# Two attention and mixture layers on 8 cores: the last prototype stage in two parts, on tiles of its own

## The chip, the cores and the metric

The kernel runs on 8 cores of one Trainium2 chip. Each core has two of the 16 sequences, of 512 tokens and 128 channels, and works through the whole network for them; the cores exchange nothing. The time is the device time of the slowest core in microseconds (us). Before the change it is 434.93 us, the median of 3 runs (434.34 to 435.11).

## What is computed

Four blocks follow one another on the residual `x`, each on the layer-normalised input and added to it: dense causal attention with a low-rank key and value, a gated mixture of 8 experts, windowed attention (16 heads), and the prototype layer. The change touches the last one alone. For one token (a vector `xf` of 128 channels) it is:

```python
d2 = x2 + p2[None, :] - 2.0 * (xf @ prototypes.T)      # 32 prototypes
w = softmax(-sqrt(max(d2, 0)) / t)
topw, topi = top_k(w, 2); topw = topw / sum(topw)
for tslot in range(2):
    h = einsum('nri,ni->nr', B[idx], xf)                # rank 16
    y = einsum('nor,nr->no', A[idx], h) + bias[idx]
    out = out + wt * y
```

The kernel does not gather. It projects each token on all 32 x 16 rank vectors at once (a product with 512 columns), multiplies the result by a weight that is zero but for the two nearest prototypes, transposes it, and multiplies by all of `A`.

## The kernel before, in words

A core's sequence is called image b (0 or 1); it has four tiles k of 128 tokens. TensorE, VectorE (DVE), ScalarE (ACT) and GpSimd (POOL) each run one list of instructions in the order in which the code issues it, and wait for one another by semaphores; an instruction that waits holds up all that stands behind it on its engine.

The last part of the program is `Local`, the windowed attention, in 19 steps (0 to 18) of 16 slots. In step s TensorE makes the scores of pair s of windows, transposes the probabilities of pair s-1 (L2122, line 2122 of the kernel), multiplies them by the values (`attend`, L2140 and L2142) and, for each fourth window, projects out one tile of 128 tokens (`out`, L2157 and L2159: 17 fp32 products). A work list, the "side", is spread over the same slots: `side.tick()` issues the next pieces of another stage after each slot. From step 10 on the side holds the 64 ticks of the prototype stage of image 0 (`proto`, use 2).

The prototype stage of image 1 (use 3, `LAST`) needs the outputs of the last local steps. Before the change it runs behind step 18, when all else is done, with its own order (`ProtoLast`). Its steps, and the names that the text uses for them:

- statistics of a tile's rows (`bn_stats`, L119), sums, mean and variance (L127 to L144) on DVE; the power -1/2 on POOL (`rstd`, L157); the normalised tile `xn` (L168) on DVE
- transposition of `xn` (L177), copy by ACT (L182), the cross products with the prototypes (L704, L707, "cross"); the squared norm of each row by ACT (L615)
- the selection on DVE: nearness (L551), the two largest (L556), membership, rank, key, largest keys (L572), the pair (L575, L576), then the two weights (L579 to L596, with a square root on POOL, L654, and an exponential on ACT, L635)
- for each tile: "down", the product with 512 columns (L664, 2 rows in the trace); "weigh" (`proto_hw`, L514) on DVE; "turn", four transpositions (L677); the copy back by ACT (L642); "up", the bias (L684) and four products (L687, or L694 for image 0); the addition to `x` (L607) on DVE; the store by DMA

For image 0 there are two free PSUM banks, called side. All four tiles' down products use the first of them, so down of tile k+1 waits until DVE has weighed tile k:

```python
if k and use != self.LAST:
    pe.wait_ge(self.hw_done.sem, self.hw_done.at(use, k))
```

`keep_warm` (L50) issues products of the identity with itself whose results nobody reads; the last stage has six of them, 12 rows of the trace, ahead of the transposed weights (L716).

Of the kernel before, what the change touches and what calls it, by code (L numbers as in the profile page):

```python
# [18 lines left out]
P = 128  # L19
# [54 lines left out]

class Side:
# [24 lines left out]
class Norm:  # L100


    def __init__(self, nc, sb, m, tag):
        self.nc, self.m = nc, m
        self.st = sb(tag + "_bn", [P, NT, 6])
        self.sums = sb(tag + "_sums", [P, 4, NT])
        self.mean = sb(tag + "_mean", [P, NT])
        self.var_eps = sb(tag + "_var_eps", [P, NT])
        self.rstd = sb(tag + "_rstd", [P, NT])
        self.xn = sb(tag + "_xn", [P, NT, D])  # L110
        s = lambda name: Signal(nc, tag + "_" + name)
        self.bn_done, self.sums_done, self.diff_done = s("bn_partials"), s("sums"), s("square_of_difference")
        self.stats_done, self.rstd_done = s("mean_var"), s("rstd")
        self.xn_done, self.turned, self.out = s("xn"), s("xn_transposed"), s("xnT")

    def vector_partials(self, u, b, ks):
# [3 lines left out]
        if k == NT - 1:  # L120
            last.then_inc(self.bn_done.sem, 1)

    def vector_sums(self, dve, u):

        nc = self.nc
        dve.wait_ge(self.bn_done.sem, self.bn_done.at(u))
# [3 lines left out]
                                       ALU.add, ALU.add).then_inc(self.sums_done.sem, 1)  # L130

    def vector_mean(self, dve, u):

        nc = self.nc
        dve.wait_ge(self.sums_done.sem, self.sums_done.at(u))
        nc.vector.tensor_scalar(self.mean[:, :], self.sums[:, 0, :], 0.5, None, ALU.mult)
        nc.vector.scalar_tensor_tensor(self.sums[:, 3, :], self.sums[:, 1, :], 0.25, self.sums[:, 1, :],
                                       ALU.mult, ALU.mult).then_inc(self.diff_done.sem, 1)

    def vector_var(self, dve, u):  # L140

        nc = self.nc
        dve.wait_ge(self.diff_done.sem, self.diff_done.at(u))
# [301 lines left out]
class ProtoLast:  # L445
    WEIGH_AT, DOWN_AT, TURN_AT, BACK_AT, UP_AT = (44, 45, 46, 47), (36, 36, 36, 36), (45, 46, 48, 50), (45, 46, 47, 48), (47, 49, 51, 52)
    WARM = 6


class Proto:  # L450
# [5 lines left out]
    LAST = 2 * NB - 1  # L456
    WEIGH_AT, DOWN_AT, TURN_AT, BACK_AT, UP_AT = (42, 48, 52, 56), (36, 46, 48, 54), (47, 50, 55, 57), (45, 60, 62, 63), (56, 58, 61, 62)

    def __init__(self, nc, sb, m):
# [23 lines left out]
        self.last_o, self.last_done = s("last_up", NT), s("last_x_added", NT)  # L483
        self.near, self.two, self.keys = s("nearness", NT), s("two_largest", NT), s("two_largest_keys", NT)
        self.top = Chain(nc, "proto_nearest_steps", 9)

    def down_bank(self, use, k):
        return self.m.main[k] if use == self.LAST else self.m.side[0]

    def on(self, use):  # L490

        return ProtoLast if use == self.LAST else self

    def norm_bank(self, use):
        return self.m.main[0] if use == self.LAST else self.m.side[0]

    def last_up_bank(self, k):
        return self.m.main[k][:, 0:D]

    def turn_bank(self, use, k):  # L500
        return self.m.main[NT + k % 2] if use == self.LAST else self.m.side[1]

    def vector(self, dve):
# [5 lines left out]
        def weigh(use, k):  # L509
# [4 lines left out]
            nc.vector.tensor_tensor(self.hw[:, k % 2], self.down_bank(use, k).rearrange("p (n r) -> p n r", r=RANK),  # L514
# [7 lines left out]
        def tick(use, b, t):  # L522
            if t == 0:
                if use and use != self.LAST:
# [3 lines left out]
                norm.vector_partials(use, b, (NT - 1,) if use == self.LAST else (0, 1))  # L528
            elif t == 1:
                if use != self.LAST:  # L530
                    norm.vector_partials(use, b, (2, 3))
# [6 lines left out]
            elif t in (9, 10):  # L538
                norm.vector_apply(dve, use, b, ((0, 1), (2, 3))[t - 9])
                if t == 10 and use == self.LAST:  # L540

                    add(use - 1, b - 1)
# [54 lines left out]
            elif t in self.on(use).WEIGH_AT:  # L597
                if t == self.on(use).WEIGH_AT[0]:
                    dve.wait_ge(self.w_done.sem, self.w_done.at(use))
                weigh(use, self.on(use).WEIGH_AT.index(t))  # L600
            elif t == 63 and use < self.LAST - 1:
                add(use, b)
            elif t == 63 and use == self.LAST:
                for k in range(NT):
                    dve.wait_ge(self.last_o.sem, k + 1)
                    xk = m.x[:, b * NT + k, :]
                    nc.vector.tensor_tensor(xk, xk, self.last_up_bank(k), ALU.add).then_inc(self.last_done.sem, 1)  # L607
        return tick

    def scalar(self, act):  # L610
# [9 lines left out]
        def tick(use, b, t):  # L620
            if t in (11, 12) and use != self.LAST:
                act.wait_ge(self.norm.xn_done.sem, self.norm.xn_done.at(use))
                square(use, ((0, 1), (2, 3))[t - 11])
            elif t == 14:
                if use == self.LAST:
                    act.wait_ge(self.norm.xn_done.sem, self.norm.xn_done.at(use))

                    act.wait_ge(self.o.sem, self.o.at(use - 1))
                    square(use, (0,))
                self.norm.scalar(act, use, self.norm_bank(use), self.xnT[:, :])  # L630
                if use == self.LAST:
                    square(use, (1, 2, 3))
# [6 lines left out]
            elif t in self.on(use).BACK_AT:  # L639
                k = self.on(use).BACK_AT.index(t)  # L640
                act.wait_ge(self.ht.sem, self.ht.at(use, k + 1))
                nc.scalar.copy(self.hwT[:, :, k * P:(k + 1) * P],  # L642
                               self.turn_bank(use, k).rearrange("p (c t) -> p c t", t=P)).then_inc(self.ht_sb.sem, 1)
# [13 lines left out]
    def tensor(self, pe):  # L657
        nc, m, norm = self.nc, self.m, self.norm

        def down(use, k):  # L660
            if k and use != self.LAST:

                pe.wait_ge(self.hw_done.sem, self.hw_done.at(use, k))
            nc.tensor.matmul(self.down_bank(use, k), self.xnT[:, k * P:(k + 1) * P], m.BT[:, :, :].rearrange("p c r -> p (c r)"),  # L664
                             start=True, stop=True).then_inc(self.h.sem, 1)

        def turn(use, k):
            pe.wait_ge(self.hw_done.sem, self.hw_done.at(use, k + 1))
            free = k - 1 if use == self.LAST else k
            if free > 0:  # L670

                pe.wait_ge(self.ht_sb.sem, self.ht_sb.at(use, free))
            elif k == 0 and use != self.LAST:
                pe.wait_ge(self.wt_sb.sem, self.wt_sb.at(use))
            flat = self.hw[:, k % 2].rearrange("p n r -> p (n r)")
            for q in range(NR // P):
                last = nc.tensor.transpose(self.turn_bank(use, k)[:, q * P:(q + 1) * P], flat[:, q * P:(q + 1) * P], m.ident[:, :])  # L677
            last.then_inc(self.ht.sem, 1)

        def last_up(k):  # L680
            if k == 0:
                pe.wait_ge(self.wt_sb.sem, self.wt_sb.at(self.LAST))
            pe.wait_ge(self.hw_done.sem, self.hw_done.at(self.LAST, k + 1))
            nc.tensor.matmul(self.last_up_bank(k), self.wT[:, :], m.proto_b[:, k, :], start=True, stop=False, skip_group_check=True)  # L684
            pe.wait_ge(self.ht_sb.sem, self.ht_sb.at(self.LAST, k + 1))
            for q in range(NR // P):
                last = nc.tensor.matmul(self.last_up_bank(k), self.hwT[:, q, k * P:(k + 1) * P], m.AT[:, q, :],  # L687
                                        start=False, stop=(q == NR // P - 1), skip_group_check=True)
            last.then_inc(self.last_o.sem, 1)
# [9 lines left out]
        def tick(use, b, t):  # L699
            if t == 12:  # L700
                norm.tensor(pe, use, self.norm_bank(use))
# [8 lines left out]
            elif t == 43:  # L710
                if use == self.LAST:

                    pe.wait_ge(self.done.sem, self.done.at(use - 1))
                    keep_warm(nc, m, m.side[0], ProtoLast.WARM)
# [3 lines left out]
            for k in range(NT):  # L718
                if t == self.on(use).TURN_AT[k]:
                    turn(use, k)  # L720
                if t == (self.on(use).DOWN_AT[0] if use == self.LAST else self.on(use).DOWN_AT[k]):
                    down(use, k)
            if t == self.on(use).UP_AT[0] and use != self.LAST:
# [6 lines left out]
            for k in range(NT):  # L730
                if t == self.on(use).UP_AT[k]:
                    last_up(k) if use == self.LAST else up(use, k)
        return tick

# [952 lines left out]
class Local:  # L1687
# [17 lines left out]
    SIDE = (86, 136)  # L1705

# [141 lines left out]
    def side_steps(self, side, s):  # L1848
        if s == self.NORM_STATS[0]:
            side.finish()  # L1850
        if s == self.AFTER:
            side.start(self.m.after_local[0], self.SIDE[1])

    def pool(self, pool, side):
# [14 lines left out]
        self.norm.pool_rstd(pool, 0)  # L1869
        add_bias(0)  # L1870
        side.tick(NC + 1)
        for s in range(self.STEPS):
            self.side_steps(side, s)
            for slot in range(self.SLOTS):
# [5 lines left out]
                if (s, slot) == self.NORM_COPY:  # L1880
                    add_bias(1)
                side.tick()
        side.finish()
        side.start(m.after_local[1], 1)
        side.finish()

    def vector(self, dve, side):
# [34 lines left out]
        def add(outs):  # L1922
            for job in outs:
# [6 lines left out]
                if b == NB - 1 and k:  # L1930
# [457 lines left out]
```

## Time and profile before

| | |
|---|---|
| median of 3 runs | 434.93 us |
| the profiled execution | 435.42 us |
| its span (first to last instruction) on core 0, the slowest | 433.8 us |
| spans of the other cores | 426.9 to 431.2 us |
| TensorE busy | 372.7 us, 86% of the span |
| VectorE, ScalarE, GpSimd busy | 51%, 56%, 37% |

The profile follows one execution on its slowest core; moments are us from the start of its span. PE is TensorE, PEld its weight loads. An fp32 matrix product has two rows in the trace. The granted clock is 1.00 where TensorE runs at 2.4 GHz and 0.50 where it runs at 1.2 GHz. The 1.6 us between span and time lie outside the first and last instruction. Busy shares are a mean over stages with different limits; what the change touches lies in the last 35 us.

### The profile page before, as it was taken

The numbers are of one execution on the slowest core, as the hardware profiler recorded it, in microseconds if no ns is written. First come the engines' busy times: TensorE is split into PE (matmuls) and PEld (weight loads), VectorE is DVE, ScalarE is ACT, GpSimd is POOL, SyncE is SP. The second block draws the span as 40 slices with busy tenths as digits, with TensorE's granted clock in tenths as the row PEclk, the third lists the DMA queues.
The fourth block names the chain that finished last, engine by engine and source line by source line (L and its number), as shares of the span: only waits on it lengthen the run. The fifth ranks groups of instructions, "written<-read, shape, count | busy, mean of one in ns | idle before, by whom it ended". The sixth has DMA issues, their size and how long they took to land. (4 is left out here: it accounts for less than half of the span.)

```text
span 433.8 us, 11296 instructions; the slowest of 8 cores (426.9 to 433.8 us)
## 1 busy us (share of the span) xinstructions
PE 372.7 (86%) x3621; PEld 276.6 (64%) x3621; DVE 222.8 (51%) x682; ACT 243.8 (56%) x877; POOL 160.3 (37%) x224
## 2 busy tenths in 40 slices
PE   4998899889969997999687487969879999989986
PEld 4574556578646766746464465548468877867765
DVE  2363475745654576466873484465243244354353
ACT  1245678868676786487732134654236575767222
POOL 5360147865444466268550111432021111232020
PEclk9987679999999997799999879995989999999999
DMA  5760221221541552210000000000000000000000
GB/s 147 150 188 16 69 64 45 56 64 38 145 147 33 175 137 51 51 48 3 0 2 2 0 0 2 3 2 2 0 2 3 2 2 2 5 2 2 3 24 26
DMA packets 21305, 18.54 MB, mean 43 GB/s; under 512 B 7808, under 2 KB 16320, under 8 KB 20992
## 3 DMA queue, kind: packets, MB, share of 16 engines
q1 hardware_dynamic: 18368, 13.63, 12.6%
q10 hardware_dynamic: 2880, 4.19, 3.2%
q8 instruction: 31, 0.51, 0.5%
q14 instruction: 26, 0.21, 0.2%
HBM read 7.32 MB, written 2.62 MB: 23 GB/s over the span
## 5 line engine op out<-in xcount | busy, mean ns | idle before, releaser
L1526 POOL TENSOR_TENSOR latent_p<-latent_p,latent_rinv 128x512 f32<-128x512 f32 (+1 forms) x96 | 83.6, 899 | 79.9 <-DVE latent_rinv L1387 79.9
L1468 ACT ACTIVATE latent_p<-bank,latent_nmax 128x128 f32<-128x128 f32 (+3 forms) x128 | 67.4, 539 | 16.1 <-DVE latent_nmax L1382 15.6
L1382 DVE TENSOR_REDUCE latent_nmax<-bank 128x1 f32<-128x384 f32 (+3 forms) x88 | 54.5, 636 | 21.8 <-PE bank L1615 21.7
L1613 PE MATMUL bank<-latent_stack,q_stack 128*128 128x128 f32 (+3 forms) x128 | 52.2, 460 | 13.4 <-ACT latent_p L1468 8.5
L1862 POOL TENSOR_TENSOR local_p<-local_p,local_rinv 128x256 f32<-128x256 f32 x32 | 19.8, 619 | 84.7 <-DVE local_rinv L1910 83.9
L1625 PE MATMUL bank<-ident,latent_p 128*128 128x128 f32 x320 | 45.2, 284 | 4.9 <-POOL latent_p L1526 3.0
L2010 ACT ACTIVATE local_p<-bank,local_nmax 128x65 f32<-128x65 f32 x128 | 38.6, 325 | 11.9 <-DVE local_nmax L1905 11.9
L1476 ACT COPY latent_pT<-bank 128x512 f32<-128x512 f32 x56 | 32.3, 593 | 20.8 <-PE bank L1625 20.4
L1625 PEld LDWEIGHTS bank<-ident,latent_p 128*128 128x128 f32 x320 | 36.8, 148 | 7.9 <-issue 7.4
L1613 PEld LDWEIGHTS bank<-latent_stack,q_stack 128*128 128x128 f32 x128 | 26.5, 210 | 23.3 <-issue 22.9
L388 PE MATMUL bank<-expert_w,moe_xnT 128*128 128x512 f32 x64 | 36.0, 671 | 2.0 <-ACT moe_wT L346 1.1
L2159 PE MATMUL bank<-M,local_zT 128*128 128x128 f32 x256 | 31.1, 282 | 0.0
L2159 PEld LDWEIGHTS bank<-M,local_zT 128*128 128x128 f32 x256 | 30.5, 199 | 0.0
L1615 PE MATMUL bank<-causal,identb 128*128 128x128 bf16 x128 | 29.9, 241 | 0.0
L1846 ACT COPY local_zT<-bank 128x512 f32<-128x512 f32 x32 | 17.4, 604 | 19.9 <-PE bank L2142 19.6
L254 DVE SCALAR_TENSOR_TENSOR x_res<-bank,moe_w,x_res 128x128 f32<-128x128 f32 x64 | 21.3, 348 | 13.2 <-PE bank L388 9.3
L2010 ACT ACTIVATION_READ_ACCUMULATOR local_p<-bank,local_nmax 128x1 f32 x128 | 27.6, 216 | 0.0
L1468 ACT ACTIVATION_READ_ACCUMULATOR latent_p<-bank,latent_nmax 128x1 f32 x128 | 27.4, 214 | 0.0
L1640 PE MATMUL bank<-latent_pT,lat 128*32 128x128 f32 x640 | 24.6, 281 | 1.5 <-ACT latent_pT L1476 0.7
L1615 PEld LDWEIGHTS bank<-causal,identb 128*128 128x128 bf16 x128 | 12.9, 101 | 15.8 <-issue 11.3
L1640 PEld LDWEIGHTS bank<-latent_pT,lat 128*32 128x32 f32 x640 | 16.0, 110 | 10.5 <-issue 9.7
L642 ACT COPY proto_hwT<-bank 128x512 f32<-128x512 f32 x16 | 9.4, 586 | 23.5 <-PE bank L677 23.5
(241 smaller groups left out, 745.3 us busy)
## 6 DMA issues: line engine op xcount, KB each, us to landing
q_stack<-q_high SPq DMA_DIRECT2D x56, 64.0 KB, 2.0
q_stack<-q_low SPq DMA_DIRECT2D x56, 64.0 KB, 2.0
Wqk<-in_L_attn_w_qkv SPq DMA_DIRECT2D x2, 512.0 KB
products_per_g<-fold_buf ACTq DMA_DIRECT2D x1, 1024.0 KB, 5.3
rows_per_h<-products_per_g ACTq DMA_DIRECT2D x1, 1024.0 KB, 7.3
products_per_h<-fold_buf ACTq DMA_DIRECT2D x1, 1024.0 KB, 4.7
x_res<-in_L_attn_x_bld SPq DMA_DIRECT2D x2, 256.0 KB, 3.7
expert_w<-in_L_ffn_expert_w SPq DMA_DIRECT2D x1, 512.0 KB, 8.4
```

The costliest lines, as they stand in the source:

```text
L254: nc.vector.scalar_tensor_tensor(xk, self.low_bank(use, k)[:, e * D:(e + 1) * D], w[:, k, e:e + 1], xk, ALU.mult, ALU.add).then_inc(mix.se ...
L388: nc.tensor.matmul(self.high_bank(use, k) if half else self.low_bank(use, k), self.xnT[:, k * P:(k + 1) * P], m.expert_w[:, half * L:(half ...
L1382: nc.vector.tensor_reduce(self.nmax[:, u % 2, j0:j1], self.scored(u, beat), AX.X, ALU.max, negate=True).then_inc(self.mx.sem, 1)
L1468: nc.scalar.activation(self.p[:, u % self.PBUFS, j, 0:n], self.scored(u, beat)[:, j - j0, :], ACT.Exp, bias=self.nmax[:, u % 2, j:j + 1], ...
L1476: nc.scalar.copy(self.pT[:, u % 2, k, :], self.bank(job)).then_inc(self.back[False].sem, 1)
L1526: last = nc.gpsimd.tensor_tensor(pu, pu, bc(self.rinv[:, u % 4, j:j + 2], 2, end - start), ALU.mult)
L1613: nc.tensor.matmul(bank[:, j - j0, :], self.qS[:, (b * NG + g) % 2, j, qb * P:(qb + 1) * P], self.latS[:, b, 0:(qb + 1) * P], start=True, ...
L1615: last = nc.tensor.matmul(bank[:, j - j0, qb * P:(qb + 1) * P], m.identb[:, :], m.causal[:, :], start=False, stop=True, skip_group_check=True)
L1625: last = nc.tensor.transpose(bank[:, j * P:(j + 1) * P], self.p[:, u % self.PBUFS, j, k * P:(k + 1) * P], m.ident[:, :])
L1640: last = nc.tensor.matmul(bank[j * LD:(j + 1) * LD, 0:P], self.lat[:, b, k, :], self.pT[:, u % 2, k, j * P:(j + 1) * P], start=(k == 0), s ...
L2010: last = nc.scalar.activation(self.p[:, v % self.PBUFS, g, u % 2 * KW:(u % 2 + 1) * KW], self.scored(u)[:, g, :], ACT.Exp, bias=self.nmax[ ...
L2159: last = nc.tensor.matmul(bank[:, 0:D], self.zT[:, h, k * P:(k + 1) * P], m.M1[:, h, :], start=False, stop=(h == H - 1))
```

## The change

A class `ProtoEnd` takes the place of use 3 of `Proto`. It works on tiles of its own, carved from `local.qk[:, 0]` (the projections of image 0, no longer read by then), so its names read `local_qk` in the order below. It splits the four tiles of image 1 into part 0 (tiles 0 to 2) and part 1 (tile 3). Part 0 goes through statistics, selection and weights in steps 15 to 17 of `Local`; part 1 follows the last step. Each tile has a down bank of its own in both versions; now two turn banks are the side banks, and the `hw` tile is no longer shared by two tiles. The six dummy products go. The last store is split in two, tile 2 and tile 3.

The banks, the slots and the class:

```diff
+class ProtoEnd:
+    PARTS = ((0, 3), (3, NT))
...
+        self.norm_banks, self.cross_banks, self.wT_banks = (main[0], Z0), (main[1], Z1), (Z0, Z1)
+        self.banks, self.turn_banks = (main[0], main[1], T, O), (side[1], side[0], side[1], side[0])
...
+    END_STATS, END_APPLY, END_TURN, END_COPY, END_CROSS = ((15, 15), (18, 0)), ((16, 5), (18, 2)), ((16, 9), (18, 4)), (16, 10), (16, 15)
+    END_NEAR, END_WEIGHTS, END_EXP = (17, 0), ((17, 5), (17, 8)), (17, 6)
```

VectorE, in the loop over slots and behind it:

```diff
+                if (s, slot) in self.END_STATS:
+                    p = self.END_STATS.index((s, slot))
+                    dve.wait_ge(self.added.sem, self.added.at(NB - 1, NT - 1 + p))
+                    end.partial(NT - 2 + p)
+                    if p == 0:
+                        end.clear()
+                    end.sums(p)
+                    end.mean_var(p)
+                if (s, slot) in self.END_APPLY:
+                    end.apply(self.END_APPLY.index((s, slot)))
+                if (s, slot) == self.END_NEAR:
+                    end.nearness(0)
+                    end.members(0)
+                    end.rank(0)
+                    end.make_key(0)
+                    end.largest_key(0)
+                    end.pair(0)
...
-        side.start(m.after_local[1], 1)
-        side.finish()
+        end.nearness(1)
+        end.members(1)
+        end.weigh(0)
+        end.rank(1)
+        end.make_key(1)
+        end.largest_key(1)
+        end.weigh(1)
+        end.pair(1)
+        end.weigh(2)
+        end.distance_gap(1)
+        end.weights(1)
+        end.add(0)
+        end.weigh(3)
+        for k in range(1, NT):
+            end.add(k)
```

TensorE, in the loop and behind it, and the stores:

```diff
+                if (s, slot) in self.END_TURN:
+                    end.turn_norm(self.END_TURN.index((s, slot)))
+                if (s, slot) == self.END_CROSS:
+                    end.cross(0)
...
+        end.cross(1)
+        end.down(0)
+        end.down(1)
+        end.turn_weights(0)
+        end.turn(0)
+        end.down(2)
+        end.turn(1)
+        end.up(0)
+        end.down(3)
+        end.turn(2)
+        end.up(1)
+        end.turn_weights(1)
+        end.turn(3)
+        end.up(2)
+        end.up(3)
...
-                    for k in (0, 2):
-                        sp.wait_ge(proto.last_done.sem, k + 2)
...
+                    for k0, k1 in ((0, 2), (2, 3), (3, 4)):
+                        sp.wait_ge(m.end.done.sem, k1)
```

The small wait methods of `Norm` now count on one semaphore (`steps`) in place of three.

**First place: VectorE between the additions of tile 2 and tile 3 of image 1** (`out(1,2)` and `out(1,3)`). `local_pT` is the copy of the last pair's transposed probabilities, which `attend` multiplies; `proto_hw` is weigh of image 0, tiles 1 to 3. Before:

```order
L1929 TENSOR_TENSOR x_res<-x_res,bank 128x128 [waits local_attended]
L119 BN_STATS proto_bn<-x_res 128x6 [waits local_x_added]
L1835 COPY local_pT<-bank 128x512 [waits local_z,local_probabilities_transposed]
L514 TENSOR_TENSOR proto_hw<-bank,proto_w 128x512 [waits proto_down]
L514 TENSOR_TENSOR proto_hw<-bank,proto_w 128x512 [waits proto_down,proto_downT] x2
L1929 TENSOR_TENSOR x_res<-x_res,bank 128x128 [waits local_attended]
```

Now, from the normalisation of part 0 on (behind the two `bn_stats` and the six instructions for mean and variance), in two contiguous pieces:

```order
L778 TENSOR_SCALAR local_qk<-x_res,local_qk 128x128 [waits end_mean_var,end_rstd]
L778 TENSOR_SCALAR local_qk<-x_res,local_qk 128x128 x2
L2048 COPY local_pT<-bank 128x512 [waits local_z,local_probabilities_transposed]
L506 TENSOR_TENSOR proto_hw<-bank,proto_w 128x512 [waits proto_down]
L783 TENSOR_SCALAR local_qk<-local_qk 128x3 [waits end_xn_squares]
L787 TENSOR_SCALAR local_qk<-bank,local_qk 128x32 [waits end_vector_steps,end_cross_products]
L787 TENSOR_SCALAR local_qk<-bank,local_qk 128x32 x2
L791 MAX local_qk<-local_qk 128x8 [waits end_vector_steps] x3
L796 TENSOR_SCALAR local_qk<-local_qk 128x6 [waits end_vector_steps]
L797 TENSOR_TENSOR local_qk<-local_qk 128x96
L798 TENSOR_TENSOR local_qk<-local_qk 128x96
L802 SCALAR_TENSOR_TENSOR local_qk<-local_qk 128x96 [waits end_vector_steps]
```

```order
L807 TENSOR_TENSOR local_qk<-local_qk,rank_back 128x96 [waits end_vector_steps]
L812 MAX local_qk<-local_qk 128x8 [waits end_vector_steps]
L812 MAX local_qk<-local_qk 128x8 x2
L817 TENSOR_TENSOR local_qk<-local_qk 128x96 [waits end_vector_steps]
L818 TENSOR_TENSOR local_qk<-local_qk 128x96
L506 TENSOR_TENSOR proto_hw<-bank,proto_w 128x512 [waits proto_down,proto_downT]
L822 TENSOR_TENSOR local_qk<-local_qk 128x3 [waits end_distances]
```

The copy of `local_pT` and weigh of tile 1 now stand behind the statistics and the normalisation of part 0, and the whole selection of part 0 stands between weigh of tile 1 and weigh of tile 2 of image 0.

**Second place: TensorE, from down of tile 2 of image 0 to `out(1,3)`.** Before:

```order
L664 MATMUL bank<-BT,proto_xnT 128x512 [waits proto_down_weighted]
L2142 MATMUL bank<-local_pT,xwin 128x512 [waits local_x_added,local_pT_copied_dve]
L2140 MATMUL bank<-local_pT,xwin 128x8x32 [waits local_z_copied_act]
L2142 MATMUL bank<-local_pT,xwin 128x8x32
L677 MATMUL bank<-ident,proto_hw 128x128 [waits proto_down_weighted,proto_downT_copied]
L677 MATMUL bank<-ident,proto_hw 128x128 x3
L664 MATMUL bank<-BT,proto_xnT 128x512 [waits proto_down_weighted]
L2157 MATMUL bank<-local_M_sum,local_x_const 128x128 [waits local_z_copied_act]
L2159 MATMUL bank<-M,local_zT 128x128 x16
L677 MATMUL bank<-ident,proto_hw 128x128 [waits proto_down_weighted,proto_downT_copied]
```

Now (L640 is down, L904 the transposition of `xn` of part 0, L911 and L914 its cross products, L652 turn, L2410 and L2408 `attend`, L2425 the head of `out(1,3)`):

```order
L640 MATMUL bank<-BT,proto_xnT 128x512 [waits proto_down_weighted]
L904 MATMUL bank<-ident,local_qk 128x128 [waits end_xn]
L904 MATMUL bank<-ident,local_qk 128x128 x2
L2410 MATMUL bank<-local_pT,xwin 128x512 [waits local_x_added,local_pT_copied_dve]
L2408 MATMUL bank<-local_pT,xwin 128x8x32 [waits local_z_copied_act]
L2410 MATMUL bank<-local_pT,xwin 128x8x32
L652 MATMUL bank<-ident,proto_hw 128x128 [waits proto_down_weighted,proto_downT_copied]
L652 MATMUL bank<-ident,proto_hw 128x128 x3
L911 MATMUL bank<-proto_sq,ident 128x96 [waits end_xnT]
L914 MATMUL bank<-protoT,local_qk 128x32 x3
L640 MATMUL bank<-BT,proto_xnT 128x512 [waits proto_down_weighted]
L2425 MATMUL bank<-local_M_sum,local_x_const 128x128 [waits local_z_copied_act]
```

Three transpositions stand ahead of `attend`, and the cross products behind turn of tile 1. The order of down of tile 3 (which waits for weigh of tile 2, `proto_down_weighted`) and `out(1,3)` is as it was.

## Rows read from the trace of the kernel before

**Rows 1.** Busy time by engine in stretches of the end, core 0.

```profile
core 0: us, PE busy (x) PEld busy (x) DVE busy (x) ACT busy (x) POOL busy (x), PEclk, DMA share, GB/s
...
398.96:409.92 10.96, 10.56 (x67) 7.45 (x68) 3.26 (x6) 3.40 (x7) 0.20 (x1) 1.00 0.01 2
...
424.42:431.32 6.90, 6.80 (x56) 6.27 (x56) 2.60 (x6) 2.34 (x4) 0.00 (x0) 1.00 0.08 21
431.32:433.80 2.48, 0.00 (x0) 0.00 (x0) 0.29 (x1) 0.00 (x0) 0.00 (x0) 1.00 0.18 53
```

**Rows 2.** Chain that ended last: start us, us, piece.

```profile
405.17 0.86 PE bank L664 x2
406.35 3.57 PE bank L2159 x32
...
412.55 2.69 PE bank L694 x24
...
428.55 0.44 PE bank L677 x4
428.98 0.22 PE bank L684 x2
429.21 0.89 PE bank L687 x8
```

**Rows 3.** Timeline, all engines, 399 to 410 us: start us, us, instruction group.

```profile
399.17 0.28 DVE L119 BATCH_NORM_STATS2 proto_bn<-x_res 128x6 f32<-128x128 f32 x1
...
400.72 0.69 DVE L1835 COPY local_pT<-bank 128x512 f32<-128x512 f32 x1 [1.27 <-PE bank L2122]
...
401.58 0.69 DVE L514 TENSOR_TENSOR proto_hw<-bank,proto_w 128x512 f32<-128x512 f32 x1 [0.17 <-PE bank L664]
...
402.42 1.10 PE L664 MATMUL bank<-BT,proto_xnT 128*128 128x512 f32 x2 [0.40 <-DVE proto_hw L514]
...
403.45 0.69 PE L2142 MATMUL bank<-local_pT,xwin 64*128 64x512 f32 x1
...
409.76 0.60 PE L677 MATMUL bank<-ident,proto_hw 128*128 128x128 f32 x4
```

**Rows 4.** Timeline, the statistics of the last image's norm.

```profile
410.23 0.48 DVE L119 BATCH_NORM_STATS2 proto_bn<-x_res 128x6 f32<-128x128 f32 x2
...
411.93 0.16 DVE L144 SCALAR_TENSOR_TENSOR proto_var_eps<-proto_sums 128x4 f32<-128x4 f32 x1
...
412.24 1.01 POOL L157 TENSOR_TENSOR proto_rstd<-proto_var_eps,neg_half 128x4 f32<-128x4 f32 x1 [13.08 <-DVE proto_var_eps L144]
...
413.42 1.12 DVE L168 TENSOR_SCALAR proto_xn<-x_res,proto_mean,proto_rstd 128x128 f32<-128x128 f32 x4 [1.33 <-POOL proto_rstd L157]
```

**Rows 5.** Timeline, choosing the two nearest prototypes of four tiles, VectorE.

```profile
417.32 0.17 DVE L546 TENSOR_SCALAR proto_x_half<-proto_x 128x4 f32<-128x4 f32 x1 [1.31 <-ACT proto_hwT L615]
...
417.93 0.73 DVE L551 TENSOR_SCALAR proto_nearness<-bank,proto_x_half 128x32 f32<-128x32 f32 x4 [0.44 <-PE bank L707]
...
421.39 0.28 DVE L576 TENSOR_TENSOR proto_second<-proto_key,proto_top_key 128x128 f32<-128x128 f32 x1
```

**Rows 6.** TensorE in four earlier stretches, core 0: busy us, granted clock last but two.

```profile
319.20:321.50 2.30, 0.01 (x1) 1.00 0.01 4
322.50:325.60 3.10, 2.98 (x73) 0.50 0.00 0
...
286.60:290.40 3.80, 0.00 (x0) 1.00 0.00 0
...
291.20:301.60 10.40, 9.14 (x101) 0.52 0.01 2
```

**Rows 7.** TensorE from 316 to 328 us: core 1, then core 7.

```profile
316.00:328.00 12.00, 11.07 (x122) 0.72 0.01 1
...
316.00:328.00 12.00, 11.45 (x199) 1.00 0.00 1
```

**Rows 8.** Stores of the output: KB each, median us from issue to landing.

```profile
out<-x_res SPq DMA_DIRECT2D x1, 256.0 KB, 2.3
out<-x_res SPq DMA_DIRECT2D x2, 128.0 KB, 1.8
```

More of the change, by code:

```diff
@@ L624, in tick @@
             elif t == 14:
[L625 to L632, printed above, removed]
+                self.norm.scalar(act, use, m.side[0], self.xnT[:, :])
             elif t == 35:
@@ L668, in turn @@
             pe.wait_ge(self.hw_done.sem, self.hw_done.at(use, k + 1))
[L669 to L673, printed above, removed]
+            if k:
+                pe.wait_ge(self.ht_sb.sem, self.ht_sb.at(use, k))
+            else:
                 pe.wait_ge(self.wt_sb.sem, self.wt_sb.at(use))
@@ L676, in turn @@
             for q in range(NR // P):
-                last = nc.tensor.transpose(self.turn_bank(use, k)[:, q * P:(q + 1) * P], flat[:, q * P:(q + 1) * P], m.ident[:, :])
+                last = nc.tensor.transpose(self.m.side[1][:, q * P:(q + 1) * P], flat[:, q * P:(q + 1) * P], m.ident[:, :])
             last.then_inc(self.ht.sem, 1)
[L680 to L689, printed above, removed]
         def up(use, k):
@@ L700, in tick @@
             if t == 12:
-                norm.tensor(pe, use, self.norm_bank(use))
+                norm.tensor(pe, use, m.side[0])
             elif t == 16:
@@ L1851, in side_steps @@
         if s == self.AFTER:
-            side.start(self.m.after_local[0], self.SIDE[1])
+            side.start(self.m.after_local, self.SIDE[1])
     def pool(self, pool, side):
@@ L1869, in pool @@
         self.norm.pool_rstd(pool, 0)
+        end = m.end.pool(pool)
         add_bias(0)
@@ L1929, in add @@
                 nc.vector.tensor_tensor(xk, xk, self.bank(job)[:, 0:D], ALU.add).then_inc(self.added.sem, 1)
-                if b == NB - 1 and k:
+                if b == NB - 1 and 0 < k < NT - 1:
                     dve.wait_ge(self.added.sem, self.added.at(b, k))
-                    m.proto.norm.vector_partials(m.proto.LAST, b, (k - 1,))
+                    end.partial(k - 1)
         def sum_M(half):
@@ L2045, in scalar @@
                         project(b, n)
+                if (s, slot) == self.END_COPY:
+                    end.square(0)
+                    end.copy_norm(0)
+                    end.square(1)
+                    end.square(2)
+                if (s, slot) == self.END_EXP:
+                    end.exp(0)
                 side.tick()
         side.finish()
-        side.start(self.m.after_local[1], 1)
-        side.finish()
+        end.square(NT - 1)
+        end.copy_norm(1)
+        end.copy_weights(0)
+        end.copy_back(0)
+        end.copy_back(1)
+        end.exp(1)
+        end.copy_back(2)
+        end.copy_weights(1)
+        end.copy_back(3)
     def tensor(self, pe, side):
@@ L2053, in tensor @@
         taken = iter(enumerate(self.jobs))
+        end = m.end.tensor(pe)
         def take(job):
@@ L2324, in program @@
             local.allocate(allocator(stack))
+            m.end.allocate(local.qk[:, 0].rearrange("p c a t -> p (c a t)"))
             with nc.Block() as block:
```

305 lines of the change are left out of this document (245 added, 60 removed).

## Prediction, made before the changed kernel was run

> **What bounds the kernel now.** I read the busy time by stretch first, then the chain that ended last, then the timeline of the last 35 us. The reader is to see where TensorE works without a pause and where it waits for VectorE. From 398.96 to 409.92 us, the last local steps with the prototype stage of image 0 beside them, TensorE is busy 10.56 of 10.96 us, and VectorE 3.26 [rows 1]. From 424.42 to 431.32 us, the turn and up products of image 1, it is busy 6.80 of 6.90 us. Between them lies a stretch that VectorE sets: the selection for four tiles takes from 417.93 to 421.67 us [rows 5]. The chain that ended last tells the same: down and `out(1,3)` to 409.92 us, the up products of image 0 to 415.24 (412.55 + 2.69), and turn, bias and up at the end [rows 2]. The last addition begins at 431.32 us, the span ends at 433.80 [rows 1]; the execution took 435.42 us, 0.49 above the median.
>
> So there are two sides to the change. It can take most of the selection out of the end. But it puts that work on VectorE in a stretch where TensorE needs VectorE promptly: down of tile k+1 of image 0 waits for weigh of tile k, and `out(1,3)` stands behind down of tile 3 on TensorE. I reckon moments of the new kernel on the same clock as those of before; up to 399.17 us both are alike.
>
> **Step 1: the normalisation of part 0 comes ahead of the `local_pT` copy.** Before, VectorE does one `bn_stats` at 399.17 and copies `local_pT` at 400.72; weigh of tile 1 follows at 401.58 and down of tile 2 at 402.42 [rows 3]. Now the copy stands behind the whole normalisation. Its price is in the same chain later: two `bn_stats` at 410.23, the variance ready at 412.09 (411.93 + 0.16), so 1.86 us [rows 4]; 0.15 to reach GpSimd. The power is 1.01 us for four columns and is not shown for three: no less than nothing, no more than 1.01, and I take 0.85, near that row. 0.17 back to VectorE (413.25 to 413.42), and three quarters of the 1.12 us for four tiles, 0.84. From 399.17 that is 3.87: `xn` is ready at 403.0. Then the copy 0.6 (start to start), weigh 0.69, and 0.15 to TensorE: down of tile 2 begins at 404.45 in place of 402.42, **2.0 us late**.
>
> **Step 2: added products.** Behind down (0.86 [rows 2]): three transpositions, 0.33 (a quarter of 0.44 each); `attend` about 1.1; turn 0.44; the cross products of part 0, four products of at most 0.22 (the bias product of rows 2 with its two rows), so up to 0.9, taken as 0.7. The cross products end at 407.9. The copies by ScalarE that they need end by 406.5 (transposed at 405.8), so ScalarE is not the one.
>
> **Step 3: the selection of part 0 comes ahead of weigh of tile 2.** For four tiles it took 3.74 us from the first nearness to the end of the pair [rows 5]. Three kinds of instruction in it come once per tile; the rest come once, on 96 columns in place of 128. The four nearness instructions take 0.73, so a tile of them 0.16 start to start; two maxima per tile cost at most as much each. I subtract 0.42 for a tile and leave the rest at full price: 3.3 us. The fixed share is large: the instruction on 4 columns takes 0.17, one on 128 columns 0.28. Lower bound three quarters, 2.8; upper 3.74.
>
> A rule speaks to this split: the Trainium skill, VectorE: DVE Perf Modes, the section on the TRN2 errata, says that each instruction pays a fixed latency, so many small tiles pay it each, and gives (N+151)/0.96 ns for an fp32 operation. An estimate from this rule of the Trainium skill gives 257 ns for 96 columns against 291 for 128, so 0.2 us off the six wide instructions and a time 0.2 us below mine. The 0.28 of rows 5 for 128 columns stands near it.
>
> Nearness begins 0.12 behind the cross products, at 408.0; weigh of tile 2 begins at 411.3, ends at 412.0, and down of tile 3 begins at 412.15. TensorE stands idle from 407.7 to 412.15, **4.4 us**. Down takes 0.86, `out(1,3)` as long as before: turn of tile 2 of image 0 begins at 416.75 in place of 409.76 [rows 3]. **7.0 us late** (2.0 + 0.33 + 0.7 + the wait, less what down and `attend` waited before).
>
> Cover that hides nothing else: the weights of part 0 (root, exponential and one weigh: 2.75 us for four tiles, from 421.67 [rows 5] to turn 0 at 424.42 [rows 1]) lie under down of tile 3 and `out(1,3)`, 4.6 us long. Queued behind weigh of tile 2 stand only these, weigh of tile 3 and the addition of `out(1,3)`, all done in time for TensorE.
>
> **Step 4: what the end gives back.** Before, from turn of tile 2 (409.76) to the end of the up products (415.24) it is 5.48 us; now the same and one transposition, 5.6, so 422.35. Statistics of one tile from 417.0 are done near 420, under it. Then cross products of one tile, 0.35: 422.7; down 0 and 1, 1.72, and the transposed weights, 0.11: 424.5. Under these VectorE adds image 0 (0.6), and does nearness and membership of one tile, about 1.2 us, so weigh 0 begins near 424.3, and turn 0 at 425.1. Rank, key and largest key, 0.8, then weigh 1, 0.69: turn 1 at 426.6. From there TensorE has four kinds of work and no wait: three turns (0.44), four of bias and up (1.11), one down (0.86) and 0.11, together 6.73 [rows 2]. The last up is done at 433.35, the last addition begins at 433.6. From turn of tile 2 to it: 16.85 us in place of 21.56 (431.32 - 409.76). **4.7 us are given back**, of 7.0. The six dummy products removed cost nothing before: they lay under the selection of VectorE. The semaphores merged in the norm change no wait.
>
> The last store is 64 KB. Rows: 1.8 us for 128 KB, 2.3 for 256 [rows 8]. Between 0 and 0.3 less; I take **0.15**.
>
> So far: 7.0 - 4.7 - 0.15 = 2.15 us more.
>
> **Step 5: the clock.** Does a pause of 4.4 us cost TensorE's clock? Two earlier pauses say yes. After one of 3.80 us (286.60 to 290.40) the granted clock was at half from 291.20 for 10.4 us; after one of 2.3 us (319.20 to 321.50) it was at half for the 3.10 us from 322.50 [rows 6], and that shorter pause left a mean clock below 1.00 on seven of the eight cores: of eight such rows the one of core 7 alone is 1.00 [rows 7]. Here the work behind the pause is dense (down, then 17 products of `out(1,3)`), as behind the shorter one, so I go by that one. Core 1's row there, a mean of 0.72 over 12 us, means 6.7 us at half; core 0 shows at least 3.10. I take half of core 1's, 3.4 us, the value near core 0's. At half the clock, half of the length is lost: **1.7 us**, up to 3.4 with the longer, and 5 with 10.4.
>
> Sum: 2.15 + 1.7 = 3.85, against this execution 439.3 us, against the median 438.8.
>
> **The rivals.** *A: the stall as above, but the clock stays at 2.4 GHz*: 434.93 + 2.15 = 437.1 us. For it: behind the pause of 3.80 us TensorE still worked 0.8 us, 290.40 to 291.20, before it fell, and core 7 kept its clock at the shorter one [rows 6, 7]; against: seven cores of eight. Chance 0.17. *B: the clock is at half for 6.7 us or more*: + 2.15 + 3.4 = 440.5, and 442 with 10.4. For it: core 1 in rows 7 and the longer pause in rows 6. Chance 0.22. *C, the other side: the pause in front of down of tile 3 isn't there*, because the selection of part 0 finishes under work of TensorE. It decides if the pause is under 4.4 - 2.15 = 2.25 us and the clock holds; with no pause the time is 434.93 + 2.15 - 4.4 = 432.7 us. For it: VectorE is busy only 3.26 of 10.96 us there [rows 1], and the other selection, of image 0, hides in earlier steps. Against: the selection is a chain of dependent instructions, it starts only with the cross products, and behind them TensorE has nothing that doesn't wait. Chance 0.06. The forecast itself, 0.55.
>
> **How the numbers follow.** This kernel's measurement tells a change of some 0.2% (0.87 us) from none. A, B and the forecast are slower by more than that: 0.94, less 0.01 for A with small prices. C gives faster 0.04 and same 0.03. Low end: A with the selection at 2.8 in place of 3.3, 436.6. High end: B at 440.5 with the selection at 3.74 and the power at 1.01, 441.1. Outside are C and the 10.4 us length, together about 0.12.
>
> **What would show it.** Step 1: the copy of `local_pT` some 2.4 us behind its place, down of tile 2 near 404.5. Step 3: a wait of TensorE of 4 to 5 us ahead of the down product in front of `out(1,3)`, released by weigh of tile 2, with the selection on 96 columns running on VectorE. Step 4: from turn of tile 2 to the last addition about 16.9 us plus what the clock costs. Step 5: a granted clock of 0.50 beginning near the end of the pause. I am wrong if VectorE reaches weigh of tile 2 early, or if ScalarE holds the cross products and lengthens the pause.

## The result and the profile after

The changed kernel takes 441.14 us, the median of its three comparable executions (440.41 to 442.51), against 435.02 us for the kernel before on the same chip: a ratio of **1.0149**, 95% interval 1.0115 to 1.0182, so some 6.5 us more. A fourth execution, at 478.29 us, had one die at a lower clock from end to end; executions of that kind are left out of every time and ratio in this document. The forecast was 438.8 us with a range to 441.1: slower, as forecast, but by 1.5% in place of 0.9%, and just past the upper end of the range.

The profiled execution took 440.41 us, with a span of 438.9 on core 0. It is 5.0 us above that of before (435.42), which is the lower end of the interval; the accounts below add up that one execution. Its moments lie 0.49 us earlier before the change has any effect: the first `bn_stats` of part 0 starts at 398.68, and the one in its place in the kernel before at 399.17 [rows 3]. I add 0.49 where moments of the two are compared.

First the busy time by stretch of the changed kernel, core 0 (columns as in [rows 1]):

```profile
398.47:403.48 5.01, 3.06 (x17) 1.74 (x18) 3.49 (x15) 2.24 (x6) 1.05 (x2) 1.00 0.01 2
403.48:409.02 5.54, 5.53 (x23) 3.45 (x23) 0.17 (x1) 2.15 (x7) 0.00 (x0) 0.69 0.00 1
409.02:413.08 4.06, 0.00 (x0) 0.03 (x1) 3.35 (x18) 0.00 (x0) 1.37 (x1) 0.69 0.00 0
413.08:419.88 6.80, 6.80 (x36) 5.77 (x37) 1.64 (x6) 0.77 (x2) 0.00 (x0) 0.69 0.01 2
428.26:436.67 8.41, 8.30 (x61) 6.91 (x61) 4.22 (x17) 2.81 (x6) 0.00 (x0) 1.00 0.06 18
436.67:438.90 2.23, 0.00 (x0) 0.00 (x0) 0.28 (x1) 0.00 (x0) 0.00 (x0) 1.00 0.20 59
```

The one stretch of 10.96 us in which TensorE was busy for 10.56 [rows 1] has become four. In the first, TensorE is busy 3.06 of 5.01 us; in the third not at all, for 4.06 us, while VectorE works. And the granted clock, 1.00 throughout before, is 0.69 in the second, third and fourth. The end itself is as dense as hoped: 8.30 of 8.41 us.

The timeline of the same core shows why TensorE stands (start us, us, instruction group; in brackets the idle time ahead and what ended it). It is the counterpart of [rows 3, 4, 5]:

```profile
398.68 0.48 DVE L757 BATCH_NORM_STATS2 local_qk<-x_res 128x6 f32<-128x128 f32 x2
...
400.01 0.16 DVE L772 SCALAR_TENSOR_TENSOR local_qk<-local_qk 128x3 f32<-128x3 f32 x1
400.32 0.85 POOL L857 TENSOR_TENSOR local_qk<-local_qk,neg_half 128x3 f32<-128x3 f32 x1 [1.65 <-DVE local_qk L772]
...
401.28 0.86 DVE L778 TENSOR_SCALAR local_qk<-x_res,local_qk 128x128 f32<-128x128 f32 x3 [1.10 <-POOL local_qk L857]
...
402.05 0.69 DVE L2048 COPY local_pT<-bank 128x512 f32<-128x512 f32 x1
...
402.65 0.68 DVE L506 TENSOR_TENSOR proto_hw<-bank,proto_w 128x512 f32<-128x512 f32 x1
...
403.48 1.83 PE L640 MATMUL bank<-BT,proto_xnT 128*128 128x512 f32 x2 [1.96 <-DVE proto_hw L506]
...
408.24 0.78 PE L914 MATMUL bank<-protoT,local_qk 128*128 128x32 f32 x6
409.13 0.57 DVE L787 TENSOR_SCALAR local_qk<-bank,local_qk 128x32 f32<-128x32 f32 x3 [1.74 <-PE bank L914]
...
412.08 0.25 DVE L818 TENSOR_TENSOR local_qk<-local_qk 128x96 f32<-128x96 f32 x1
412.25 0.68 DVE L506 TENSOR_TENSOR proto_hw<-bank,proto_w 128x512 f32<-128x512 f32 x1
...
413.08 2.04 PE L640 MATMUL bank<-BT,proto_xnT 128*128 128x512 f32 x2 [4.06 <-DVE proto_hw L506]
...
415.35 4.70 PE L2427 MATMUL bank<-M,local_zT 128*128 128x128 f32 x32
419.88 0.60 PE L652 MATMUL bank<-ident,proto_hw 128*128 128x128 f32 x4
```

L640 is down and L506 weigh. Each of the two waits is a down product of image 0 that waits for weigh. Ahead of the first (**first pause, 1.96 us**) VectorE does the norm of part 0 and only then the copy and weigh; ahead of the second (**second pause, 4.06 us**) it does the whole selection, L787 to L818. The same down product that took 1.10 us [rows 3] takes 1.83 behind the first and 2.04 behind the second: TensorE is at 1.2 GHz. TensorE alone, in the two stretches at the lower clock (busy us, granted clock behind them):

```profile
403.85:407.15 3.30, 3.30 (x10) 0.50 0.01 2
410.40:417.30 6.90, 4.22 (x14) 0.51 0.01 2
```

So the clock falls twice: 0.2 us behind the end of the first pause (at 403.7, a little ahead of the first row), and during the second. Half of the work in these stretches is time lost: 1.65 us of 3.30, and 2.1 of 4.22. The lower clock costs nothing while TensorE stands idle, so what a fall costs hangs on how much of it lies inside the pause: here the second fall begins at 410.5, and 2.6 of its 6.8 us are idle.

### The profile page after: what moved, and what is told of

Its sections match the earlier page's. It is cut to its first block and busy times, and to the rows that moved or that the text cites. A ratio compares the mean times of both kernels' runs of the same rounds, so it can differ in the third digit from the quotient of the medians.

```text
span 438.9 us, 11333 instructions; the slowest of 8 cores (433.0 to 438.9 us)
## 1 busy us (share of the span) xinstructions
PE 375.5 (86%) x3612; PEld 278.6 (63%) x3612; DVE 225.2 (51%) x703; ACT 244.8 (56%) x880; POOL 161.2 (37%) x226
## 5 line engine op out<-in xcount | busy, mean ns | idle before, releaser
L2427 PE MATMUL bank<-M,local_zT 128*128 128x128 f32 x256 | 32.0, 286 | 0.0
L2427 PEld LDWEIGHTS bank<-M,local_zT 128*128 128x128 f32 x256 | 31.5, 204 | 0.0
L2410 PE MATMUL bank<-local_pT,xwin 64*128 64x512 f32 (+1 forms) x64 | 19.9, 545 | 3.8 <-DVE local_pT L2048 3.8
L1851 PEld LDWEIGHTS bank<-latent_pT,lat 128*32 128x32 f32 x640 | 16.0, 110 | 10.6 <-issue 9.7
```

The source lines that it names most:

```text
L1851: last = nc.tensor.matmul(bank[j * LD:(j + 1) * LD, 0:P], self.lat[:, b, k, :], self.pT[:, u % 2, k, j * P:(j + 1) * P], start=(k == 0), s ...
L2410: nc.tensor.matmul(z, self.xwin[k, b, w // 2, :], pT, start=True, stop=True).then_inc(self.z.sem, 1)
L2427: last = nc.tensor.matmul(bank[:, 0:D], self.zT[:, h, k * P:(k + 1) * P], m.M1[:, h, :], start=False, stop=(h == H - 1))
```

## The experiments

The theory after the result: two pauses of TensorE, each a down product behind a weigh that VectorE does too late, and for each pause a further price, the clock. The rivals: that the clock costs nothing and the pauses are all; that only the long pause matters; and that the split itself (more and smaller instructions, tiles of its own, no dummy products) is what costs. A ratio is to the kernel before, with its 95% interval; "points" are hundredths of that ratio, 4.35 us each.

| kernel | ratio | 95% | median us |
|---|---|---|---|
| changed | 1.0149 | 1.0115 to 1.0182 | 441.14 |
| e1_weigh_first | 0.9997 | 0.9968 to 1.0025 | 434.62 |
| e2_copy_first | 1.0076 | 1.0051 to 1.0101 | 438.36 |
| e3_filled | 1.0045 | 1.0023 to 1.0067 | 437.13 |
| e4_reordered | 0.9906 | 0.9870 to 0.9942 | 432.11 |
| e5_fill_first | 1.0072 | 1.0047 to 1.0097 | 438.65 |
| e6_fill_second | 1.0102 | 1.0073 to 1.0130 | 439.16 |
| e7_no_dummies | 1.0038 | 1.0023 to 1.0053 | 437.61 |
| e8_weigh0_early | 0.9927 | 0.9910 to 0.9945 | 433.02 |

The changed kernel was timed in three executions, the others in 5 to 12 executions and in other sets of runs, in which the kernel before had a median of 435.27 (e1 to e4) or 436.06 us (e5 to e8). That is why ratios and not medians are compared. The quotients of these medians differ from the ratios by up to 0.3 points (e6: 1.0071 and 1.0102), so a few tenths of a point decide nothing. Each pair (a, b) in the edits is a step of `Local` and a slot in it.

**e1: weigh of tile 2 ahead of the selection.** One slot later for the selection of part 0, and nothing else:

```
-    END_NEAR, END_WEIGHTS, END_EXP = (17, 0), ((17, 5), (17, 8)), (17, 6)
+    END_NEAR, END_WEIGHTS, END_EXP = (17, 1), ((17, 5), (17, 8)), (17, 6)
```

> Edit: the selection of part 0 moves one slot later on VectorE and GpSimd, so weigh of tile 2 of image 0 stands ahead of it. If the pause ahead of down of tile 3 (4.1 us) and the half clock behind it (2.1 us lost) are part of the loss, both go; weigh of tile 3 then waits for the selection, about 1 us at the bias product: 441.1 - 6.2 + 1.0 = 435.9 us, ratio to before 1.000 to 1.004. If the loss lies in the split work itself (more instructions, tiles in other memory, one more store), the time stays near 441.

Measured: 0.9997, 1.52 points less than the changed kernel, some 6.6 us. The waits of TensorE from 398 to 420 us, on the slowest core of its profile (what waited for what: us in total, times, longest):

```profile
PE bank L640 <- DVE proto_hw L506: 2.0, 1, 2.0
PE bank L688 <- DVE proto_hw L506: 0.5, 1, 0.5
```

The second pause is gone; of it 0.5 us is left further on. The first is there as before, and so is its fall of the clock: the mean granted clock of TensorE from 396 to 420 us is 0.93 on seven cores, where the changed kernel has 0.79. (Core 0 has the same pause, 1.95 us, and stays at 1.00.) Pause and clock together, 4.06 + 2.1 = 6.2 us, less 0.5, is 5.7 us of the 6.6 measured, and the intervals of the two ratios hold it. The split, with all its smaller instructions, is there in full, the first pause and its fall too, and yet the kernel stands where it was before: the split itself isn't what costs.

**e2: the copy and weigh of tile 1 ahead of the norm's last part.** The normalisation goes from slot (16, 5) to (16, 9), its transpositions and their copy to (16, 12):

```
-    ... ((16, 5), (18, 2)), ((16, 9), (18, 4)), (16, 10), (16, 15)
+    ... ((16, 9), (18, 2)), ((16, 12), (18, 4)), (16, 12), (16, 15)
```

> Edit: the local_pT copy and weigh of tile 1 stand ahead of the normalisation of part 0 on VectorE, and its transposition behind attend. If the first pause (1.96 us) and the half clock from 403.85 to 407.15 (1.65 us lost) count in full, down of tile 2 comes 1.7 us earlier and the cross products about 3.2 to 3.4 us earlier, and the second pause stays: about 437.9 us, ratio 1.006 to 1.008. If a pause of 2 us costs only itself, about 439.4. If the second pause alone makes the loss, 441.

Measured: 1.0076, 0.73 points or 3.2 us less than the changed kernel. TensorE of core 5, the slowest in its profile:

```profile
400.39 1.10 PE L640 MATMUL bank<-BT,proto_xnT 128*128 128x512 f32 x2 [0.40 <-DVE proto_hw L506]
...
408.86 2.04 PE L640 MATMUL bank<-BT,proto_xnT 128*128 128x512 f32 x2 [4.06 <-DVE proto_hw L506]
```

The first pause has shrunk from 1.96 to 0.40 us and the down product behind it is back at 1.10; the second is unchanged, 4.06 and 2.04. By the falls of the changed kernel it should give back 1.56 of pause and 1.65 of clock, 3.2 us, and that is what was measured. Its interval (up to 1.0101) lies below that of the changed kernel (from 1.0115): **the rival that only the long pause matters is out.** With e1, each pause is shown by itself. The second fall isn't quite as in the changed kernel, though. TensorE of core 5, then of core 0 (busy us, granted clock, DMA share, GB/s):

```profile
396.00:420.00 24.00, 19.26 (x116) 0.86 0.00 1
```

```profile
396.00:420.00 24.00, 19.26 (x117) 0.93 0.01 4
```

Cores 1 and 5 have 0.86, a fall of 6.8 us of which some 2.3 are lost; the other six have 0.93, half that length, but it begins at the pause's end or behind it, so 1.7 us are lost. By core that makes 3.0 to 3.6 us given back in place of 3.2.

**e3: both pauses filled.** The changed kernel, with products of the identity by itself in the two places, 7 and 16 of them. They feed nothing:

```
+            if use == 2 and t in (48, 54):
+                keep_warm(nc, m, m.main[0], 7 if t == 48 else 16)
```

> Edit: the changed kernel with 7 dummy products in the first pause and 16 in the second, nothing moved. The pauses stay, only the clock is held. If the clock costs 1.65 + 2.1 us, the time is 441.1 - 3.7 = 437.4 us, ratio 1.005 to 1.007; if the clock costs nothing, 441; if the products run over into the path, up to 0.5 us more.

Measured: 1.0045. This is the experiment on the clock alone: VectorE is as late as in the changed kernel, and the down products wait for it just as long, but TensorE isn't idle. Core 0 of its profile, where L50 are the added products (each counts twice) and L2429 is `out(1,3)`:

```profile
401.48 1.73 PE L50 MATMUL bank<-ident 128*128 128x128 f32 x14
...
403.59 1.10 PE L640 MATMUL bank<-BT,proto_xnT 128*128 128x512 f32 x2 [0.39 <-DVE proto_hw L506]
...
407.32 3.82 PE L50 MATMUL bank<-ident 128*128 128x128 f32 x32
411.55 1.10 PE L640 MATMUL bank<-BT,proto_xnT 128*128 128x512 f32 x2 [0.41 <-DVE proto_hw L506]
412.48 0.38 PE L2427 MATMUL bank<-local_M_sum,local_x_const 128*128 128x128 f32 x2
412.70 3.74 PE L2429 MATMUL bank<-M,local_zT 128*128 128x128 f32 x32
```

The down products take 1.10 us again, in place of 1.83 and 2.04, and `out(1,3)` 3.74 in place of 4.70. TensorE of the same core, before that of core 0 of the changed kernel (busy us, granted clock, DMA share, GB/s):

```profile
396.00:420.00 24.00, 23.20 (x173) 1.00 0.01 2
```

```profile
396.00:420.00 24.00, 17.98 (x100) 0.79 0.00 1
```

The granted clock is 1.00 on all eight cores, against 0.79 on seven and 0.86 on one. 1.04 points, 4.5 us, came back, of which the profile accounts for 1.65 + 2.1 = 3.75; by the intervals of the ratios it can be 2.1 to 6.9. The intervals of the two ratios lie apart (up to 1.0067, from 1.0115): **the rival that the clock costs nothing is out.** What is left, 0.45% or 1.96 us, is the cost of the change without the clock; the prediction had 2.15 for it.

**e4: a version built from this.** The norm of part 0 as in e2, the copy of its transposed tiles and its cross products later, and the selection behind weigh of tile 2, so that it lies beside `out(1,3)`:

```
-    ... ((16, 5), (18, 2)), ((16, 9), (18, 4)), (16, 10), (16, 15)
-    END_NEAR, END_WEIGHTS, END_EXP = (17, 0), ((17, 5), (17, 8)), (17, 6)
+    ... ((16, 9), (18, 2)), ((16, 12), (18, 4)), (16, 15), (17, 5)
+    END_NEAR, END_WEIGHTS, END_EXP = (17, 10), ((17, 11), (17, 12)), (18, 2)
```

> Edit: both moves, the selection of part 0 and its weights behind weigh of tile 3, the cross products behind down of tile 3, the copies of z ahead of the normalised tile's on ScalarE, the exponential behind the copy of tile 1. No pause is left ahead of out(1,3), only 0.33 + 0.7 us of added products: turn of tile 2 at 409.9 in place of 419.9 on the changed kernel's clock, then 16.8 us as before: about 431.1 us, ratio 0.990 to 0.993. If the loss lies in the split itself, over 435.

Measured: 0.9906, interval 0.9870 to 0.9942: **4.1 us faster than the kernel before, and 10.6 faster than the changed one.** The waits of TensorE from 398 to 432 us on its slowest core, 5, come to 1.1 us:

```profile
PE bank L932 <- DVE local_qk L840: 0.5, 1, 0.5
PE bank L640 <- DVE proto_hw L506: 0.4, 1, 0.4
PE bank L911 <- ACT local_qk L879: 0.2, 1, 0.2
```

The stretch of `out(1,3)` there (columns as above):

```profile
408.47:412.04 3.57, 3.57 (x35) 3.57 (x33) 2.72 (x17) 0.23 (x1) 1.37 (x1) 1.00 0.00 0
```

TensorE is busy for all of the 3.57 us and VectorE for 2.72: the selection, which stood in front of TensorE for 4.06 us, now runs beside it. The clock is 1.00 on all eight cores from 396 to 420 us, and later falls only where TensorE has no work left.

**e5 and e6: one pause filled, the other left.** The edit of e3 for `t == 48` alone (7 products), and for `t == 54` alone (16 products).

> Edit: the changed kernel with 7 dummy products in the first pause alone (ahead of down of tile 2). If the 3.4 us at half clock behind the first pause cost 1.65 us, the time falls by about that from 1.0149 of before: ratio 1.010 to 1.012. If only the second pause's clock costs, 1.014 to 1.015.

> Edit: the changed kernel with 16 dummy products in the second pause alone (ahead of down of tile 3). The second fall costs 2.1 us in the trace (half of 4.2 us of work at half clock), so ratio 1.009 to 1.011; with the first fall as the whole cost, 1.014 to 1.015.

Measured: 1.0072 and 1.0102, so 0.77 and 0.47 points less than the changed kernel, 3.3 and 2.0 us; e3 gave 1.04 for both. e6 agrees with what the second stretch at half clock is worth, 2.1 us, but its interval overlaps that of the changed kernel, so by itself it shows little. e5 lies clear of the changed kernel: the clock behind the first pause costs something, though its pause is as long as before. It gave twice the 1.65 us of that stretch, but the intervals leave 0.8 to 5.9 us, so the size isn't settled by it. Nor does its profile speak for more than 1.65: filling the first pause changed where the second fall lies. Here core 0, then core 6, TensorE over 24 us and in the part of the second fall that lies behind the pause:

```profile
396.00:420.00 24.00, 19.55 (x116) 0.86 0.00 1
409.08:414.90 5.82, 5.82 (x21) 0.50 0.00 0
```

```profile
396.00:420.00 24.00, 19.54 (x126) 0.93 0.01 1
411.70:415.10 3.40, 3.39 (x10) 0.50 0.00 0
```

Both have the second pause of 4.06 us. On core 0 the fall lasts 6.8 us and begins only 0.9 us ahead of the pause's end, so 2.9 us of work are lost in it, more than the 2.1 of the changed kernel; on core 6 it lasts 3.4 us and 1.7 are lost. Five cores are like core 0, three like core 6. The same pause thus cost 1.7, 2.1 to 2.7 (changed kernel) or 2.9 us of clock, by where the fall began; what sets that isn't shown. From its profile e5 should give back 0.85 us (3.75 less 2.9) on five cores and 2.05 (3.75 less 1.7) on three. The 3.3 measured is more than that.

**e7: the dummy products of before.** Here the kernel before without the six dummy products of its last stage, and nothing else changed: `WARM = 6` becomes `WARM = 0`.

> Edit: the kernel before the change without the six dummy products of its last stage. They lie in a pause of 2.4 us (421.1 to 423.5). By the prediction's step they cost nothing when removed: ratio 1.000. If a pause of 2 us takes the clock down, as the first pause of the changed kernel did, up to half of 3.4 us is lost: 1.7 us, ratio 1.002 to 1.004.

Measured: 1.0038, interval 1.0023 to 1.0053, 1.7 us slower. TensorE of core 1, the slowest, first the product that ends the wait, then by stretch:

```profile
423.45 0.30 PE L716 MATMUL bank<-ident,proto_w 128*128 128x128 f32 x1 [2.28 <-DVE proto_w L596]
```

```profile
421.00:425.00 4.00, 1.16 (x7) 1.00 0.00 0
425.00:429.00 4.00, 4.00 (x21) 0.57 0.01 4
```

Without them the wait for the weights of the last image is a pause, and the work behind it runs at 0.57. From 418 to 434 us every core had a mean clock of 0.81 to 0.89, where the kernel before had 0.95 to 1.00. On each core it is one fall of 3.4 us in which TensorE works nearly throughout: 1.5 to 1.7 us lost, which is the 1.7 measured.

**e8: weigh 0 of the last image one place earlier.** e4 with the call `end.weigh(0)` moved ahead of `end.nearness(1)` on VectorE, against the wait for L840 in the rows of e4.

> Edit: the reordered kernel with weigh of tile 0 of image 1 ahead of the nearness of tile 3. Turn of tile 0 no longer waits (0.53 us and what lies ahead of it): 0.5 us less than the reordered one, ratio 0.989 to 0.990; if the selection of tile 3 then ends the last weigh, no gain, 0.991.

Measured: 0.9927, interval 0.9910 to 0.9945: nothing gained over e4, whose interval it lies in. Core 5 of its profile:

```profile
PE bank L932 <- DVE local_qk L840: 1.3, 1, 1.3
PE bank L911 <- ACT local_qk L879: 0.2, 1, 0.2
```

The wait of 0.5 us ahead of turn 0 became one of 1.3 ahead of turn 1: more of the selection of part 1 now stands between the two weighs on VectorE, and TensorE meets it one tile later. All eight cores have this wait of 1.3 us, and on none does the clock fall while TensorE still has work.

## Why the prediction was wrong in size and right in the place

**What bounds it, and where it goes (steps 1, 3).** Right. Down of tile 2 starts 1.55 us late (403.48 + 0.49 less 402.42); 2.0 were forecast. The norm of part 0 is ready 3.46 us after its start (401.28 + 0.86 = 402.14), not 3.87. What was too dear is the statistics, 1.49 us to the variance (400.01 + 0.16 - 398.68) where 1.86 was taken from [rows 4]; the power on three columns took the 0.85 taken for it. The second pause is 4.06 us, forecast 4.4 (by the prediction's own moments, 407.9 to 412.15, it would be 4.25); VectorE spends 3.1 us from nearness to the start of weigh (409.13 to 412.25), forecast 3.3. Six wide instructions take 0.25 to 0.26 us each on 96 columns where 128 took 0.28 [rows 5]. (The estimate from the Trainium skill, VectorE: DVE Perf Modes, the section on the TRN2 errata, was 257 ns for 96 columns, from a formula given there for an fp32 `tensor_tensor` addition. The rows agree with it, and the selection is 0.2 us shorter than forecast, as that estimate had it.)

**The added products (step 2).** From down of tile 2 to the end of the cross products it is 5.54 us. Less 1.65 for the clock that is 3.89; 3.4 were reckoned (0.86 + 0.33 + 1.1 + 0.44 + 0.7). The largest part of the difference is the cross products: in e3, at full clock, they take 0.98 us (406.50 to 407.48), where 0.7 was taken. From down of tile 3 to turn of tile 2 it is 6.80, less 2.1 for the clock 4.7; 4.6 was reckoned.

**What the end gives back (step 4).** Right. From turn of tile 2 to the last addition: 436.67 - 419.88 = 16.79 us, forecast 16.85. The wait ahead of turn 0 is 0.53 us and there is no further one. The last store gave 0.25 (2.48 to 2.23), forecast 0.15.

**The clock (step 5): this is the step that failed.** It asked "does a pause of 4.4 us cost TensorE's clock?", priced that one fall at 1.7 us, and never put the same question to the first pause. But step 1 had made a pause too: in its own terms 0.40 us as before and 2.0 more, 2.4 us; as measured, 1.96. That is about as long as the 2.30 us of [rows 6] which had brought the clock down on seven of eight cores [rows 7]. It did so here as well, on seven of eight cores: 3.30 us of work at half, **1.65 us that stood in no sum**. The second cost 2.1 us. That is 3.75 in place of 1.7, and e3 puts both together at 4.5. In the last addition the account closes: 437.16 (436.67 + 0.49) - 431.32 = 5.84 us late, of which 3.75 for the clock and 2.09 for the rest, where the prediction had 1.7 and 2.3. Of these 5.84 the span shows 5.1, less the 0.49 at the start and 0.25 at the store. With both falls at these lengths the prediction would have been 434.93 + 2.15 + 1.65 + 2.1 = 440.8 us, a ratio of 1.0135, within the interval of the measurement and 0.3 us under the upper end of the stated range.

The choice between two lengths, 3.4 or 6.7 us, failed less: at the second pause the lower clock did last 6.8 us, like core 1 of [rows 7] and against the 3.4 taken, but 2.6 us of it lie inside the pause, where there is nothing to lose.

**"The six dummy products removed cost nothing before"** is true and missed the point. e7 shows that they gave the kernel before 0.38%. The changed kernel doesn't lack them, as the wait that they covered is 0.53 us in it and the clock is 1.00 there; a version that had kept that wait would have paid for it.

**The rivals.** A, the clock stays: didn't happen by itself, but e3 made it so, and came to 1.96 us where A had 2.15. B, half clock for 6.7 us or more: nearest to the truth in its time, 440.5, but for another reason, one long fall instead of two. C, no pause: didn't happen in the changed kernel; e4 is this rival, reached by another order. With no pauses and no fall it stands 10.6 us below the changed kernel; C had it at 432.7 us against 434.93 and e4 is at 0.9906 of before, 430.8 on that scale. C counted only the second pause as avoidable. The upper end of the range was too low because it held no case in which the clock falls twice.

What stays open is why the ratio, 6.5 us, is above the 5.0 of the profiled execution. Each execution's time is that of its slowest core, and which core that is changes from one to the next (core 0, 6 and 5 in the three). The interval reaches down to 5.0.

## What to carry to other kernels

Wherever a change makes TensorE wait, price each pause twice: its length, and half of the work that then runs at the lower clock; and ask it of every pause that the sum makes, the 2 us one as well as the 4 us one. (Waits of up to 1.3 us cost no clock in these kernels.) Work for VectorE that is moved beside TensorE must go behind the instruction that TensorE waits for next: one slot in the table of e1 was worth 1.5%. Before dummy products are called free, take them out of the kernel by themselves: they may be what holds the clock.

## What the runs showed of the hardware

- A pause of 1.94 to 1.96 us behind busy TensorE took the granted clock to 0.50 for 3.4 us on seven of eight cores in the changed kernel and in e1, and a wait of 2.3 us, with one of 0.56 behind it, did on all eight in e7. Shorter waits never did: 0.4 us (e3, e4), 0.94 and 0.56 (kernel before, behind its dummy products), 1.3 (e8, all eight cores).
- Behind the pause of 4.06 us it was at half for 6.8 us (changed kernel, five cores of e5, two of e2) or 3.4 us (three cores of e5, six of e2). The longer fall began inside the pause, the shorter at its end or behind it; they cost 2.1 to 2.9 and 1.7 us.
- 7 and 16 products of the identity in the pauses kept the clock at 1.00 on all eight cores. They delayed nothing: behind them the down product still waited 0.4 us for weigh.
- GpSimd's power took 0.85 us on three columns, 1.37 on six, 0.71 on two and 0.55 on one, after 1.01 on four [rows 4].
